# A graph layer with a routed expert layer on one core: the opening stage in another order

## What was changed

The two bf16 parts of the prefixes are stacked in the partitions of one tensor (`parts`: rows 0 to 24 the high part, rows 32 to 56 the low part), so that a block's rank takes two products instead of three; the counting product writes each block's count in both row groups for that. The first four blocks' rank products are issued ahead of the product that sums the tile tables. On VectorE the statistics of x, their aggregation and the tables for the tiles are placed between the maxima over the blocks. The shifted keys `next_i` are loaded ahead of x, h is stored in three parts and a tail as its blocks are done, and the weight loads are issued behind the first group of tiles' one-hot matrices.

```diff
@@ -37,6 +37,9 @@
 GROUPS_X = FT // ES
 YG = 8
 NONE = -1048576.0
+LO = 32
+KR = LO + (N + P - 1) // P
+H_PART = 8
 FULL = E // P
 MAIN = -(-E // P)
 FAR = 65536.0
@@ -133,8 +136,7 @@
         low_i = carve(RC, I32)
         rank = carve(RC)
         prefix = carve(RC)
-        pre_hi = carve(RC, BF16)
-        pre_lo = carve(RC, BF16)
+        parts = carve(RC + 1, BF16)
         row_i = low_i
         carve = carver(X, 0, UNROLL * XS)
         tile_n = carve(TILES)
@@ -150,8 +152,9 @@
         sign_out = carve(RC + 1, BF16)
         sgn = carve(NBLK + 1)
         half_b = carve(NBLK)
-        one_col = carve(2 * NBLK, BF16)
-        ident_h = carve(P, BF16)
+        one_col = carve(NBLK + KR, BF16)
+        both = carve(NBLK)
+        both_h = carve(NBLK + 1, BF16)
         ones_h = carve(P, BF16)
         lower = carve(P)
         lower_h = carve(P, BF16)
@@ -264,7 +267,7 @@
         f_xT_ps = [banks[i][:, 0:2 * P] for i in range(3)]
         f_hT_ps = [banks[3 + i][:, 0:P] for i in range(2)]
         f_o_ps = [banks[5 + i][:, 0:D] for i in range(3)]
-        t_ps = banks[0][0:NBLK, 0:RC]
+        t_ps = banks[0][0:KR, 0:RC]
         tot_ps = [banks[2][:, 0:NBLK], banks[1][:, 0:NBLK]]
         base_ps = banks[2][:, 64:64 + NBLK]
         dis_ps = banks[3][:, 0:1]
@@ -283,17 +286,17 @@
         @block.sync
         def _(sp):
 
-            for i, k in ((FROM, src), (TO, dst)):
+            for i, k in ((TO, dst), (FROM, src)):
                 sp.dma_start(keys[0:RP, i * RC:(i + 1) * RC],
                              k.rearrange("(p c) -> p c", c=RC)).then_inc(keys_in, 16)
             sp.wait_ge(const_ready, 3)
-            sp.dma_start(x_sb[:, 0:(NBLK - 1) * D],
-                         x[0:(NBLK - 1) * P, :].rearrange("(p b) d -> p (b d)", p=P)).then_inc(x_in, 16)
-            sp.dma_start(x_sb[0:TAIL, (NBLK - 1) * D:], x[(NBLK - 1) * P:N, :]).then_inc(x_in, 16)
             last = (RP - 1) * RC
             sp.dma_start(next_i[0:RP - 1, :], dst[1:last + 1].rearrange("(p c) -> p c", c=RC)).then_inc(next_in, 16)
             sp.dma_start(next_i[RP - 1:RP, 0:RC - 1],
                          dst[last + 1:E].rearrange("(a c) -> a c", a=1)).then_inc(next_in, 16)
+            sp.dma_start(x_sb[:, 0:(NBLK - 1) * D],
+                         x[0:(NBLK - 1) * P, :].rearrange("(p b) d -> p (b d)", p=P)).then_inc(x_in, 16)
+            sp.dma_start(x_sb[0:TAIL, (NBLK - 1) * D:], x[(NBLK - 1) * P:N, :]).then_inc(x_in, 16)
 
             sp.wait_ge(const_ready, EMPTY_AT)
             g_n = (TILES - FULL) // EMPTY
@@ -435,7 +438,7 @@
             g.memset(one_col, 0.0).then_inc(const_ready, 1)
             g.wait_ge(const_ready, 5)
             g.memset(empty.rearrange("p (a w) -> p a w", w=SENT)[:, :, SENT - 1], NONE).then_inc(const_ready, 1)
-            g.memset(one_col[:, NBLK - 1:NBLK], 1.0).then_inc(const_ready, 1)
+            g.memset(one_col[:, NBLK - 1:NBLK + LO:LO], 1.0).then_inc(const_ready, 1)
             g.memset(ones_m[:, :], 1.0).then_inc(const_ready, 1)
             g.memset(ident[:, :], 0.0).then_inc(const_ready, 1)
             g.memset(before[:, :], 1.0).then_inc(const_ready, 1)
@@ -484,7 +487,7 @@
                         in_=mt[0:RP, c, :], in_offset=None).then_inc(to_out, 16)
                 g.wait_ge(to_out, 16 * RC)
             g.nop().then_inc(tables_done, 1)
-            g.wait_ge(h_out, 32)
+            g.wait_ge(h_out, 64)
             g.wait_ge(from_init, 16 * (NBLK + 1))
 
             def gather(u, word, table_rows, at_, signal):
@@ -584,9 +587,12 @@
             for b in range(NBLK):
                 a.activation(h_sb[:, b * D:(b + 1) * D], x_sb[:, b * D:(b + 1) * D], ACT.Identity,
                              scale=sm(0, NBLK)[:, b:b + 1], bias=sm(2, NBLK)[:, b:b + 1]).then_inc(h_rows, 1)
+                if (b + 1) % H_PART == 0:
+                    b0 = b + 1 - H_PART
+                    a.wait_ge(h_rows, b + 1)
+                    a.dma_start(h_dram[0:(NBLK - 1) * P, :].rearrange("(p b) d -> p (b d)", p=P)[:, b0 * D:(b + 1) * D],
+                                h_sb[:, b0 * D:(b + 1) * D]).then_inc(h_out, 16)
             a.wait_ge(h_rows, NBLK)
-            a.dma_start(h_dram[0:(NBLK - 1) * P, :].rearrange("(p b) d -> p (b d)", p=P),
-                        h_sb[:, 0:(NBLK - 1) * D]).then_inc(h_out, 16)
             a.dma_start(h_dram[(NBLK - 1) * P:N, :], h_sb[0:TAIL, (NBLK - 1) * D:]).then_inc(h_out, 16)
 
             a.wait_ge(tiles_summed, 1)
@@ -598,12 +604,6 @@
             half = MEMBER_END // 2
             for a0, a1 in ((0, half), (half, MEMBER_END)):
                 a.activation(arena[:, a0:a1], zero_c.broadcast_to([P, a1 - a0]), ACT.Copy).then_inc(evicted, 1)
-            a.wait_ge(h_out, 32)
-            wr = w_raw.rearrange("p (d o i) -> p d o i", d=2, o=2)
-            for i, w in ((TO, w_fwd), (FROM, w_back)):
-                a.dma_start(wr[:, i], w.rearrange("(o p) i -> p o i", p=P)).then_inc(w_in, 16)
-            a.wait_ge(flag_ready, 1)
-
             def one_hot(n, u, key):
 
                 a.activation(dist[:, (u % 2) * P:(u % 2 + 1) * P], iota_f[:, :], ACT.Square, bias=key).then_inc(dist_ready, 1)
@@ -629,7 +629,13 @@
                     a.wait_ge(key_done, n + 1)
                     one_hot(n, u, key_blk[:, u:u + 1])
 
-            with a.Fori(0, W_GROUP) as k:
+            a.wait_ge(flag_ready, 1)
+            keyed(0)
+            a.wait_ge(h_out, 64)
+            wr = w_raw.rearrange("p (d o i) -> p d o i", d=2, o=2)
+            for i, w in ((TO, w_fwd), (FROM, w_back)):
+                a.dma_start(wr[:, i], w.rearrange("(o p) i -> p o i", p=P)).then_inc(w_in, 16)
+            with a.Fori(1, W_GROUP) as k:
                 keyed(k)
             a.wait_ge(tables_done, 1)
             a.wait_ge(from_init, 16 * (NBLK + 1))
@@ -782,25 +788,24 @@
 
             v.wait_ge(tot_ready, 1)
             v.wait_ge(const_ready, CONSTS)
-            done(v.tensor_reduce(tot_col[0:NBLK, 0:1], t_ps, AX.X, ALU.add))
+            done(v.tensor_reduce(tot_col[0:NBLK, 0:1], t_ps[0:NBLK, :], AX.X, ALU.add))
             v.tensor_scalar(diag[0:NBLK, :], ident[0:NBLK, 0:NBLK], tot_col[0:NBLK, 0:1], None,
                             ALU.mult).then_inc(tot_asked, 1)
-            done(v.tensor_copy(ident_h, ident[:, :]))
+            done(v.tensor_tensor(both[0:KR, :], ident[0:KR, 0:NBLK], ident[0:KR, LO:LO + NBLK], ALU.add))
+            done(v.tensor_copy(both_h[0:KR, 0:NBLK], both[0:KR, :]))
             done(v.tensor_copy(ones_h, ones_m[:, :]))
             v.tensor_copy(lower_h, lower[:, :]).then_inc(prefix_ready, 1)
-            v.wait_ge(x_in, 32)
-            statistics(0, 5)
             v.wait_ge(tot_ready, 2)
             starts(FROM)
             done(v.tensor_scalar(sm(8, NBLK), tend[:, FROM * NBLK:], float(P), -float(P), ALU.mult, ALU.add))
             done(v.tensor_scalar(sm(8, NBLK), sm(8, NBLK), 0.0, None, ALU.max))
             v.tensor_copy(last_row_i[:, :], sm(8, NBLK)[0:1, :]).then_inc(last_known, 1)
-            done(v.tensor_tensor(own[0:NBLK, 0:NBLK], tile_f[0:NBLK, FROM * NBLK:], ident[0:NBLK, 0:NBLK], ALU.mult))
-            done(v.tensor_reduce(tot_col[0:NBLK, 1:2], own[0:NBLK, 0:NBLK], AX.X, ALU.add))
-            done(v.tensor_tensor_scan(prefix[0:NBLK, :], ones_m[0:NBLK, 0:1].broadcast_to([NBLK, RC]), t_ps,
-                                      tot_col[0:NBLK, 1:2], ALU.mult, ALU.add))
-            done(v.tensor_copy(pre_hi[0:NBLK, 0:RC], prefix[0:NBLK, :]))
-            v.tensor_tensor(pre_lo[0:NBLK, 0:RC], prefix[0:NBLK, :], pre_hi[0:NBLK, 0:RC],
+            done(v.tensor_tensor(own[0:KR, 0:NBLK], tile_f[0:KR, FROM * NBLK:], both[0:KR, :], ALU.mult))
+            done(v.tensor_reduce(tot_col[0:KR, 1:2], own[0:KR, 0:NBLK], AX.X, ALU.add))
+            done(v.tensor_tensor_scan(prefix[0:KR, :], ones_m[0:KR, 0:1].broadcast_to([KR, RC]), t_ps,
+                                      tot_col[0:KR, 1:2], ALU.mult, ALU.add))
+            done(v.tensor_copy(parts[0:KR, 0:RC], prefix[0:KR, :]))
+            v.tensor_tensor(parts[LO:KR, 0:RC], prefix[LO:KR, :], parts[LO:KR, 0:RC],
                             ALU.subtract).then_inc(prefix_ready, 1)
 
             v.wait_ge(tot_ready, 3)
@@ -809,10 +814,11 @@
             done(v.tensor_copy(flag_i[0:1, :], in_order[0:1, :]))
             v.nop().then_inc(flag_known, 1)
 
+            v.wait_ge(x_in, 32)
+            statistics(0, 7)
             v.wait_ge(counted, NBLK - 1)
             done(v.tensor_tensor(cnt[0:RP, 0:NBLK], sgn[0:RP, 0:NBLK], sgn[0:RP, 1:NBLK + 1], ALU.subtract))
             v.tensor_scalar(cnt[0:RP, 0:NBLK], cnt[0:RP, 0:NBLK], 0.5, None, ALU.mult).then_inc(tot_asked, 1)
-            statistics(5, 8)
             v.wait_ge(tot_ready, 4)
             starts(TO)
             done(v.tensor_tensor(off[0:RP, 0:NBLK], base_ps[0:RP, :], tile_f[0:RP, 0:NBLK], ALU.add))
@@ -841,24 +847,52 @@
                 else:
                     ins.then_inc(past_ready, 1)
 
```

(87 more changed lines are left out.)

## The program it belongs to

```python
def _calc_messages(H, E, idx, W, b):
    Hh = H[idx]
    raw = jnp.concatenate([Hh, E, Hh + E, Hh * E], axis=1)
    return raw @ W.T + b
heads, tails = ht[:, 0], ht[:, 1]                 # src, dst
messages_fwd = _calc_messages(H, E, heads, W_fwd, b_fwd)
messages_back = _calc_messages(H, E, tails, W_back, b_back)
agg = segment_sum(concat([messages_fwd, messages_back]), concat([tails, heads]), n)
agg = agg / jnp.maximum(cnt, 1.0)[:, None]
x = jax.nn.leaky_relu(agg, LEAKY_SLOPE) + H
out = layernorm(x) * gamma + beta                 # added to the input x
...
x = x + ffn(layernorm(x))    # argmax router over 32 experts, D=256 -> 64 -> 256, relu, relu
```

## Where the time went without the edit

| | |
|---|---|
| median of 3 runs | 2255.58 us |
| the profiled execution, its time / its span | 2260.0 us / 2258.2 us |
| busy: TensorE, VectorE, ScalarE, GpSimd | 74%, 67%, 52%, 60% |
| mean granted TensorE clock | 0.882 |
| first block mask (VectorE) | at 9.89 us |
| last of the sign counts on ScalarE ends, L571 | 27.53 us |
| first statistics of x, L754 | at 23.15 us |
| first rank product, L1195 | at 37.37 us |
| first maximum, L861 | at 44.97 us |
| slots written to the table, L863 | at 76.60 us, 0.55 us |
| VectorE's tables for the tiles, L888 to L900 | 78.11 to 82.47 us |
| first load of a tile, L337 | at 89.12 us |

### Its profile

How to read it: one execution, slowest core, us unless ns; L and a number is a source line. 1 busy time by engine, 2 the same in 40 slices (tenths; PEclk the granted TensorE clock), 3 DMA queues, 4 the chain that set the end, 5 groups by cost and what they waited for, 6 DMA issues and landing times.

```text
span 2258.2 us, 38782 instructions
## 1 busy us (share of the span) xinstructions
PE 1661.5 (74%) x5334; PEld 978.2 (43%) x5334; DVE 1507.7 (67%) x3247; ACT 1178.5 (52%) x3433; POOL 1351.7 (60%) x1413
## 2 busy tenths in 40 slices
PE   4566666666666766676668999999999989882581
PEld 1233333332332333333334555555555567771571
DVE  6464666665656655565558999999999857775132
ACT  6455566656665656665566555555555433330240
POOL 3276777777777777777775777777777600002104
PEclk6689888889888888889989999999999999995795
DMA  6557555555555555555555767767667721050344
GB/s 186 183 154 254 153 155 150 153 150 156 148 156 154 151 153 154 157 152 152 156 152 156 202 197 205 203 195 205 196 200 206 178 45 33 28 100 33 120 144 136
DMA packets 297903, 347.70 MB, mean 154 GB/s; under 512 B 112179, under 2 KB 251638, under 8 KB 296593
## 3 DMA queue, kind: packets, MB, share of 16 engines
q1 hardware_dynamic: 231224, 158.05, 26.2%
q0 software_dynamic: 64992, 176.66, 26.1%
q10 hardware_dynamic: 1654, 12.64, 1.4%
HBM read 260.17 MB, written 87.11 MB: 154 GB/s over the span
## 4 chain that ended last, share of the span: by engine, by line
PE 30%; issue 23%; POOL 20%; DMA 14%; DVE 9%; DVEq 1%; ACT 1%; POOLq 1%; SPq 1%; ACTq 0%
PE ps L1227 16%; POOL X L491 10%; PE ps L1228 8%; POOL rows_by_src L500 7%; DMA X<-h_rows,X 3%; DMA rows_by_src<-X,slot_to 3%; DMA X<-to_table 2%; DMA outputs_by_expert<-X 2%; PE ps L1252 1%; POOL rows_by_expert L547 1%; POOL X L557 1%; DMA X<-rows_by_src 1%; PE ps L1323 1%; DMA arena<-in_dst_dram 1%; DVE arena L960 1%
## 5 line engine op out<-in xcount | busy, mean ns | idle before, releaser
L1227 PE MATMUL ps<-X,PROH 128*128 128x512 f32 x1760 | 1016.2, 661 | 409.6 <-DVE PROH L931 408.3
L491 POOL DMA_INDIRECT X<-h_rows,X x880 | 844.9, 960 | 351.7 <-issue 217.9
L946 DVE TENSOR_TENSOR arena<-arena,ps 128x769 f32 x880 | 835.9, 950 | 23.0 <-PE ps L1228 21.8
L612 ACT ACTIVATE PROH<-dist,ones_m 128x128 f32<-128x128 f32 x880 | 353.4, 402 | 593.5 <-PE ps L1228 561.0
L931 DVE TENSOR_TENSOR PROH<-X 128x256 f32<-128x256 f32 x880 | 378.5, 430 | 394.4 <-DMA X<-h_rows,X 292.2
L1227 PEld LDWEIGHTS ps<-X,PROH 128*128 128x128 f32 x1760 | 343.9, 208 | 549.5 <-DVE PROH L931 503.9
L1228 PEld LDWEIGHTS ps<-PROH 128*128 128x128 f32 x1760 | 359.8, 204 | 476.7 <-issue 476.7
L1228 PE MATMUL ps<-PROH 128*128 128x257 f32 x1760 | 560.6, 402 | 0.0
L500 POOL DMA_INDIRECT rows_by_src<-X,slot_to x416 | 420.8, 1012 | 141.1 <-issue 120.4
L609 ACT ACTIVATE dist<-iota_f,key_blk 128x128 f32<-128x128 f32 x440 | 176.7, 402 | 14.4
L609 ACT ACTIVATE dist<-iota_f,X 128x128 f32<-128x128 f32 x440 | 170.8, 388 | 1.1 <-DMA X<-rows_by_src 1.1
(11 more groups left out here) (215 smaller groups left out, 977.8 us busy)
## 6 DMA issues: line engine op xcount, KB each, us to landing
X<-rows_by_src SPq DMA_DIRECT2D x440, 129.0 KB
X<-in_edge_attr_dram SPq DMA_DIRECT2D x440, 128.0 KB
X<-h_rows,X POOLq DMA_INDIRECT x880
rows_by_expert<-w_gnn ACTq DMA_DIRECT2D x1, 7168.0 KB
X<-rows_by_expert SPq DMA_DIRECT2D x14, 512.0 KB, 3.9
outputs_by_expert<-X SPq DMA_DIRECT2D x14, 512.0 KB, 3.1
X<-to_table SPq DMA_DIRECT2D x440, 3.0 KB
rows_by_src<-X,slot_to POOLq DMA_INDIRECT x416, 2.7
```

The source lines that it names most:

```text
L491: g.indirect_dma_start(out=Xv[:, u, at_:at_ + D], out_offset=None, in_=table_rows[:, :], in_offset=bass.IndirectOffsetOnAxis(ap=Xi[:, u, 2 ...
L612: a.activation(OHv[:, u % RING, :], dist[:, (u % 2) * P:(u % 2 + 1) * P], ACT.Relu, scale=-1.0, bias=ones_m[:, 0:1]).then_inc(oh_ready, 1)
L946: v.tensor_tensor(sums, sums, ps[u % RING][:, 0:SW], ALU.add).then_inc(summed, 1)
L1227: nc.tensor.matmul(acc[:, 0:512], OHv[:, u % RING, :], Xv[:, u, 0:2 * D], start=True, stop=True)
```

## Timing with the edit

Change in run time: -0.77%.

| | before | after |
|---|---|---|
| median, same chip, 4 runs each | 2256.97 us (2253.83 to 2261.09) | 2239.85 us (2238.61 to 2241.10) |
| ratio | | 0.9923, 95% interval 0.9905 to 0.9941 |
| the profiled execution, its time / its span | 2260.0 / 2258.2 us | 2240.1 / 2238.3 us |
| mean granted TensorE clock | 0.882 | 0.883 |
| first sign count on ScalarE starts | 9.00 us | 8.24 us |

The change saves 17.1 us by the medians; the interval of the ratio is 13 to 21 us. (The kernel before has a fourth run here; its first three gave the median of 2255.58 us.) The traces place 16.6 us of it ahead of the first load of a tile. From there to the first clearing of sums it took 185.6 us before and 187.3 us after, so 1.7 us are lost again.

A forecast was written before the change was run, and what follows sets the result against it. One chain was taken to bound the opening: VectorE's wait and statistics, TensorE's products, then the edge table's store. Maxima -11 us, store -3 and first tiles +1 gave about -13 us: 2242.5 us, range 2236 to 2250.

The forecast's parts named there:

- What bounds the opening: Before the pass over tiles: VectorE's wait and statistics, then TensorE's three products, 1.44 us a block for 21 blocks, then the store.
- Start of the maxima near 35 us, 10 us earlier: VectorE's first maximum: about 2 us from earlier shifted keys, 5.63 us of statistics and some 2.4 us of aggregation and scales leave.
- Shorter blocks give only 1 us net: Maxima over the blocks: one product less, about 1.09 us a block, but VectorE's added work leaves 1 us; end near 65.5 us.
- The tables among the maxima: VectorE's 4.4 us of tables were counted among the maxima, where a ring of four banks hides only part.
- The store, 10.16 to about 7 us: Edge table's store behind the maxima: no longer meets the weight loads and may take about 7 us, -3 us.
- Weight loads in the first tiles, +1 us: First tiles, paced by DMA and GpSimd: the 2 MB of weight loads now fall there and cost 1 us.
- The sum: Whole kernel: -11 us to the last maximum, -3 store, +1 first tiles, about -13 us; the passes behind unchanged.
- The way to the other side: Second pass, bound by TensorE: granted clock a hundredth lower costs some 10 us more than gained, about 2265 us; slower 0.03.

## Afterwards

### Why the prediction was right, and which steps missed

**The main cause.** The kernel was forecast at 2242.5 us (2236 to 2250) and took 2239.85 us. It became 17 us faster because VectorE's statistics, aggregation and scales were moved into time in which it had waited for TensorE between maxima, because TensorE has one product less to make in each block, and because the edge table's store behind the maxima no longer meets the weight loads. Counted from the first sign count to the last maximum, the opening takes 67.57 us before and 55.27 us after. With both parts of the maxima undone it takes 66.86 us; with only the statistics among the maxima 58.87 us; with only two products a block 60.74 us. So the order alone is worth 8.0 us, the product alone 6.1 us, and both together 11.6 us. The store took 10.16 us before and 6.58 us after. With the maxima's two parts undone and the weight loads put back, the whole kernel took 1.0002 (0.9989 to 1.0015) of the time before. What is left of the change there, the order of the key loads, the ranks begun early, the tables among the maxima and h's store in parts, adds nothing that this time shows. What these add beside the other parts, in the changed kernel, was not tested one by one.

**What bounds the opening: right.** The prediction said that three products, 0.55 + 0.54 + 0.35 = 1.44 us, set the pace of 21 blocks. VectorE stood idle for 16.2 us among the maxima of the kernel before, and for 1.3 us after. The products whose weights differ from those of the product ahead cost 0.54 us, the one with the same weights again 0.35 us. The Trainium skill's "TensorE: Matmul & The Clock Gate", section "Back-to-back issue gap", gives columns over 1.2 as the gap in ns of an isolated product at the lower level; an estimate by it for 425 columns is 354 ns, and the trace's 0.35 us agrees. Both products that are left change weights, so a block now costs TensorE 1.08 us (1.09 was predicted).

**Start of the maxima near 35 us, 10 us earlier: right.** It is 34.23 us, 10.7 us earlier. The prediction capped the gain from the earlier shifted keys by ScalarE's sign counts, at about 2 us. The counts were read 2.7 us earlier, 0.76 us of it because the keys themselves had landed earlier in that execution, which leaves 2.0 us. With both parts undone and the earlier keys kept, the counts were still read 18.58 us after the first sign count instead of 20.53, yet at the last maximum only 0.7 us of these 2.0 were left (66.86 against 67.57 us). The rest went between the counts and the first maximum, 16.7 us there and 15.4 us before: 18 statistics stand there instead of 17 (5.99 against 5.63 us), and the clearing of `pos`, 0.45 us, stands ahead of them, where before it ran while VectorE waited for ScalarE's square root. What the earlier keys are worth in the changed kernel was not tested alone.

**Shorter blocks give only 1 us net: wrong.** The last maximum was put near 65.5 us and ended at 63.51 us. The time from the first to the last maximum shrank by 2.3 us (31.6 to 29.3 us), and a third product put back costs 3.6 us. The prediction charged each of the first six blocks 1.0 + 0.65 us on VectorE; they took 1.49 us, since a maximum and the statistics next to it overlap a little: the second maximum starts at 35.73 us, 1.50 us after the first. These six terms make up 1.0 us of the 1.3 that the step was too small.

**The tables among the maxima: a cost that the change may not have needed.** The prediction counted their 4.4 us among the maxima. Before, they ran from 78.11 to 82.47 us, while the edge table's store was under way (77.57 to 87.73 us), and so off the chain of waits. In the changed kernel they stand in that chain from 51.3 to 55.6 us, and TensorE then idles for 1.30 us until a bank is read. No run puts them back alone, so what this move gives or costs is open.

**The two parts hide each other.** With the statistics among the maxima VectorE sets the pace first, from 34 to 56 us, and with a third product still up to 47 us; so of that product's 21 x 0.35 = 7.4 us only 3.6 show. With the statistics in front TensorE sets the pace from the first block that needs a bank again, and each product counts. Undone singly the parts cost 3.6 and 5.5 us, together 11.6 us.

**The store, 10.16 to about 7 us: right in size, and the weight loads are the cause.** It took 6.58 us. With the maxima's two parts undone it took 5.46 us with the weight loads behind the first tiles and 9.88 us with them ahead, issued 1.5 us before the store; the two kernels differ in nothing else, though they ran on two chips. That the loads come from ScalarE's queue and the store from SyncE's doesn't part them: the Trainium skill's "DMA: Bandwidth & Descriptors", section "Issuing engines are not separate DMA queues", says that all run on the same 16 engines and interleave, and the 5.46 and 9.88 us agree. But the loads' own new place is not what keeps them off the store in the changed kernel. With the weight loads alone put back the store took 6.63 us: the loads overwrite h's buffer and wait for h's store, so they were issued 3.0 us behind the start of the edge table's store, which the earlier end of the maxima had brought forward. That kernel took 0.9933 (0.9912 to 0.9954) of the time before, and the changed kernel 0.9923 and 0.9933 in its two measurements. The last 1.1 us, 6.58 against 5.46, fit the third part of h's store. It is issued at 60.44 us in the changed kernel, and with the weight loads alone put back (60.77 us there) what waits for it goes at 67.85 us, so it runs beside the edge table's store; in the three kernels whose edge table was stored later, from 68.97, 70.60 and 77.23 us on, that store took 5.45, 5.46 and 5.46 us.

**Weight loads in the first tiles, +1 us: the size is near, the cause is not shown.** From the first load of a tile to the first clearing of sums it took 185.6 us before and 187.3 us after, 1.7 us more. But the two kernels that differ only in the place of the weight loads took 185.5 us with the loads among the tiles and 185.9 us with them ahead, on two chips. The others with the loads among the tiles took 186.2, 187.7 and 189.6 us, a spread wider than the 1.7 us. That the loads meet the tiles' transfers is seen in the chain of waits, just behind their issue at 88.2 us:

```profile
88.10 6.48 DMA rows_by_src<-X,slot_to
...
94.79 5.15 DMA X<-to_table
```

**The sum.** -10.7 us at the first maximum, -2.3 us over the maxima, -3.6 us in the store: -16.6 us at the first load of a tile, where -14 was predicted; +1.7 us in the first pass (+1). That gives -14.9 us; the medians differ by 17.1 us, with an interval of 13 to 21, and the changed kernel measured once more, on another chip, lay 15.1 us below the kernel before (ratio 0.9933, 0.9916 to 0.9950). The profiled executions differ by another 5 us behind the second pass, in code that the change doesn't touch; this was not followed up.

**The way to the other side,** a lower clock in the second pass: it did not come. The mean granted clock of the whole span was 0.882 before and 0.883 after.

### What to carry to other kernels

Where one engine waits for another in a ring of buffers, its idle time is the place for work that stands in front of that loop; read it off the waits of the consuming line (here 16.2 us). A piece longer than the ring holds costs the producer: the tables, 4.4 us in one piece, outlast the 4 x 1.08 = 4.3 us in which four banks are filled, and TensorE idled for 1.2 to 1.3 us behind them. Work that already runs beside a transfer, off the chain of waits, need not be moved in. Two such gains are not to be added: what the order alone and the shorter block alone save (8.0 and 6.1 us) comes to 11.6 us together, as the pace passes to the other engine. A load that nobody needs soon should not be issued just ahead of a store on which all wait (9.88 against 5.46 us); and before it is moved, see what its buffer waits for.

### What the runs showed of the hardware

- A bf16 product of 425 columns at 1.2 GHz took 0.54 us where its weights differed from those of the product ahead (25, 57 or 125 rows) and 0.35 us where they were the same (25 rows). In the trace of the kernel before, new weights are loaded (0.18 us) only when the product behind them starts, while the same weights once more are loaded (0.23 us) under the product ahead. So merging the two products that share weights saved the cheap one.

```profile
46.16 0.18 PEld L1196 LDWEIGHTS ps<-w_gnn,X 25*125 25x125 bf16 x1 [0.36 <-issue]
46.16 0.61 PE L1196 MATMUL ps<-w_gnn,X 25*125 25x425 bf16 x1
46.21 0.23 PEld L1197 LDWEIGHTS ps<-w_gnn,X 25*125 25x125 bf16 x1
46.57 0.56 PE L1197 MATMUL ps<-w_gnn,X 25*125 25x425 bf16 x1
```

- A 1.27 MB store took 5.46 us with no other large transfer beside it, 6.5 to 6.6 us in the three runs in which a 1 MB store was still under way at its start, and 9.9 to 10.2 us beside 2 MB of loads issued 1.5 us ahead of it. The same loads issued 3.0 us behind its start left it at 6.63 us.
- TensorE stayed at the lower level (granted clock 0.50) through the maxima, though it was busy for 9.71 of 12 us there.
